# Expert down product of a routed feed-forward layer, computed as three fp32r products of split operands

**Trace summary.** The page is one execution under the profiler, slowest core; times in us unless marked ns, Lnnn a source line. Parts: engine busy times, 40 slices in busy tenths (PEclk is TensorE's granted clock), DMA queues, the critical chain, the costliest instruction groups (busy, mean ns, idle before and its releaser), DMA issues.

```text
span 999.9 us, 25313 instructions
## 1 busy us (share of the span) xinstructions
PE 762.5 (76%) x6318; PEld 700.5 (70%) x6319; DVE 591.9 (59%) x2350; ACT 518.4 (52%) x1155; POOL 602.7 (60%) x618
## 2 busy tenths in 40 slices
PE   4888988888987888421999999999999999960000
PEld 4877887887886877410999989898999999950000
DVE  4777777777777777440444444444444435427996
ACT  5667667667667666100555655555555555530000
POOL 1026667667667676772466667676766676763543
PEclk9989778779779789655999999999999999985555
DMA  4457767677777687368565666566666666619995
GB/s 123 139 168 236 234 234 240 228 229 239 234 233 239 230 259 245 115 168 221 168 198 179 203 190 197 178 200 189 196 188 197 188 183 195 197 31 423 421 421 236
DMA packets 142586, 214.70 MB, mean 215 GB/s; under 512 B 49058, under 2 KB 105644, under 8 KB 138416
## 3 DMA queue, kind: packets, MB, share of 16 engines
q1 hardware_dynamic: 109872, 134.79, 42.8%
q0 software_dynamic: 26112, 72.53, 20.2%
q10 hardware_dynamic: 6528, 6.63, 2.2%
HBM read 98.61 MB, written 119.44 MB: 218 GB/s over the span
## 4 chain that ended last, share of the span: by engine, by line
PE 41%; DMA 9%; DVE 3%; issue 2%; ACTq 1%; POOL 1%; SPq 0%; ACT 0%; POOLq 0%; DVEq 0%
PE psum L1153 19%; PE psum L1163 12%; DMA part<-parts 7%; PE psum L1142 6%; PE psum L1171 3%; DMA table<-pad_row 2%; ACTq L668 1%; DVE part L1005 1%; DVE part L1001 1%; DVE total L1011 0%; POOL table L515 0%; DMA rows<-table 0%; ACTq L135 0%; POOL parts L553 0%; PE psum L1107 0%
## 5 line engine op out<-in xcount | busy, mean ns | idle before, releaser
L553 POOL DMA_INDIRECT parts<-y,targets x288 | 283.7, 985 | 155.8 <-issue 109.0
L515 POOL DMA_INDIRECT table<-row,slot x256 | 251.3, 982 | 88.1 <-issue 84.8
L1153 PE MATMUL psum<-w_gu,x_t 128*128 x1152 | 213.0, 328 | 0.0
L982 DVE SCALAR_TENSOR_TENSOR inner<-gated,weight,psum 128x96 f32<-128x96 f32 x288 | 77.5, 311 | 189.8 <-ACT gated L682 189.8
L1153 PEld LDWEIGHTS psum<-w_gu,x_t 128*128 128x128 f32 x1152 | 184.9, 191 | 0.3
L1163 PE MATMUL psum<-w_dn,h_t 96*128 x576 | 148.4, 379 | 1.9 <-ACT h_t L695 1.9
L690 ACT COPY y<-psum 128x512 f32<-128x512 f32 x144 | 84.4, 586 | 83.8 <-PE psum L1163 81.3
L1142 PE MATMUL psum<-con,rows 128*128 128x128 f32 x576 | 88.1, 276 | 35.2 <-DMA rows<-table 32.1
L1163 PEld LDWEIGHTS psum<-w_dn,h_t 96*128 96x128 f32 x576 | 105.3, 190 | 10.3 <-issue 2.4
L676 ACT COPY x_t<-psum 128x512 f32<-128x512 f32 x144 | 85.4, 593 | 47.0 <-PE psum L1142 46.5
L1032 PE MATMUL psum<-k_t,q_t 128*128 128x256 f32 x512 | 95.5, 341 | 0.0
(11 more groups left out here) (107 smaller groups left out, 1080.4 us busy)
## 6 DMA issues: line engine op xcount, KB each, us to landing
rows<-table SPq DMA_DIRECT2D x288, 148.5 KB
parts<-zeros SPq DMA_DIRECT2D x32, 1024.0 KB
part<-parts SPq DMA_DIRECT2D x32, 1024.0 KB, 14.0
parts<-y,targets POOLq DMA_INDIRECT x288, 2.4
x_q<-x SPq DMA_DIRECT2D x32, 128.0 KB
x_r<-x SPq DMA_DIRECT2D x32, 128.0 KB
table<-row,slot POOLq DMA_INDIRECT x256
out<-done ACTq DMA_DIRECT2D x8, 512.0 KB, 14.4
```

The lines of the kernel that those rows point to most:

```text
L515: pool.indirect_dma_start(out=table[:, :], out_offset=bass.IndirectOffsetOnAxis(ap=slot[u.r][:, k:k + 1], axis=0), in_=row[u.r][:, :], in_ ...
L553: pool.indirect_dma_start(out=parts[:, :], out_offset=bass.IndirectOffsetOnAxis(ap=targets[s.r][:, i:i + 1], axis=0), in_=y[s.slot(4)][:, ...
L1153: last = pe.matmul(gu_p[s.slot(2)][:, 2 * I * i:2 * I * (i + 1)], x_t[s.slot(2)][:, i, c, :], w_gu[:, c, bass.ds(at * (2 * I), 2 * I)], st ...
```

**Timings so far.**

| what | value |
| --- | --- |
| median of 3 runs | 1005.36 us (998.66 to 1006.79) |
| profiled execution | 1001.78 us, span 999.9 us |
| TensorE busy over the span | 762.5 us (76%) |
| VectorE, ScalarE, GpSimd busy | 591.9, 518.4, 602.7 us |
| 500 to 600 us (stage B) | TensorE 98.99, VectorE 44.88, ScalarE 58.03, GpSimd 68.01 us busy, clock 1.00 |
| 200 to 250 us (stage A) | TensorE 42.44 us busy, clock 0.84 |
| down product, 500 to 870 us | 513 records, mean 379 ns |
| ScalarE activation 128x1024 (L581) | mean 1031 ns |
| chain that ended last | TensorE 41% of the span, padding of the table 2% |

**Reference program.**

```python
x = x + xattn(layernorm(x), ctx, ctx)        # 64 x 64 tokens, 32 query heads of 8, 8 key heads
x = x + ffn(layernorm(x), gate_w, w_gate, w_up, w_down)

# ffn: T = 4096 tokens, H = 256, 32 experts, top 8, INTER = 96, capacity C = 2048 per expert
probs = softmax(x @ gate_w)
w, sel = top_k(probs, 8)
w = w / sum(w)
xg = x_pad[t_slot].reshape(E, C, H)           # tokens gathered by expert
g = einsum('ech,ehi->eci', xg, w_gate)
u = einsum('ech,ehi->eci', xg, w_up)
y = einsum('eci,eih->ech', silu(g) * u, w_down)   # the down product
out = zeros.at[t_slot].add(w_slot * y)
```

**Modification.** The weights of the down product are loaded into `w_raw`. In the last three frames of stage A and behind them, ScalarE rounds them to fp32r in eight pieces of 1024 columns (`hi`), and VectorE subtracts to get the rest (`lo`, which lies where `w_raw` lies). In stage B the copy of the transposed inner tile out of PSUM writes fp32r (`h_hi`), VectorE subtracts it from PSUM (`h_lo`), and TensorE sums three fp32r products, hi·hi, hi·lo and lo·hi, in place of one float32 product.

```diff
+TERMS = ((1, 1), (1, 0), (0, 1))
+SPLIT = 4 * E
+SPLITS = NX * E // SPLIT
...
-        w_dn = sb("w_dn", [I, NX * E])
...
         sb = allocate(phase_a)
+        w_raw = sb("w_raw", [I, NX * E])
...
         sb = allocate(phase_b)
+        w_dn = [sb(f"w_dn_{x}", [I, NX * E], F32R) for x in ("lo", "hi")]
...
-        h_t = [sb(f"h_t{i}", [I, 2, P]) for i in range(2)]
+        h_t = [[sb(f"h_t_{x}{i}", [I, 2, P], F32R) for i in range(2)] for x in ("lo", "hi")]
...
+        def split_at(n):
+
+            return [slice(i * SPLIT, (i + 1) * SPLIT) for i in range(3 * n, min(3 * n + 3, SPLITS))]
...
+                if isinstance(t.q, int) and t.n >= NT:         # ScalarE, at the end of a frame
+                    if t.n == NT:
+
+                        act.wait_ge(weights_in, 16 * WEIGHTS)
+                        act.wait_ge(attended[1], NT)
+                    for p in split_at(t.n - NT):
+                        act.copy(w_dn[1][:, p], w_raw[:, p]).then_inc(w_rounded, 1)
...
-                    act.copy(h_t[h.slot(2)][:, :, :].rearrange("i k t -> i (k t)"),
-                             h_t_p[h.slot(2)][0:I, 0:2 * P]).then_inc(h_copied, 1)
+                    act.copy(h_t[1][h.slot(2)][:, :, :].rearrange("i k t -> i (k t)"),
+                             h_t_p[h.slot(2)][0:I, 0:2 * P]).then_inc(h_hi, 1)
...
+                if isinstance(t.q, int) and t.n > NT:          # VectorE, at the end of a frame
+                    split_weights(t.n - NT - 1)
+
+            def split_weights(n):
+
+                for p in split_at(n):
+                    dve.wait_ge(w_rounded, p.stop // SPLIT)
+                    dve.tensor_tensor(w_dn[0][:, p], w_raw[:, p], w_dn[1][:, p].bitcast(F32),
+                                      ALU.subtract).then_inc(w_split, 1)
...
             dve.tensor_copy(pad_f[0:1, 0:1], pad_f[0:1, 0:1]).then_inc(routed, 1)
+            split_weights(2)
             dve.wait_ge(routed, 2)
...
                     last.then_inc(inner_made, 1)
+                if h.within(NS):                               # VectorE, h = the frame one step back
+                    dve.wait_ge(h_hi, h.n + 1)
+                    if due(h.n - 1):
+                        dve.wait_ge(y_made, h.n - 1)
+                    dve.tensor_tensor(h_t[0][h.slot(2)][:, :, :].rearrange("i k t -> i (k t)"),
+                                      h_t_p[h.slot(2)][0:I, 0:2 * P],
+                                      h_t[1][h.slot(2)][:, :, :].rearrange("i k t -> i (k t)").bitcast(F32),
+                                      ALU.subtract).then_inc(h_lo, 1)
...
+            pe.wait_ge(w_split, SPLITS)
...
-                    pe.wait_ge(h_copied, b.n + 1)
+                    pe.wait_ge(h_lo, b.n + 1)
...
-                        last = pe.matmul(y_p[b.slot(2)][:, i * E:(i + 1) * E], h_t[b.slot(2)][:, i, :],
-                                         w_dn[:, bass.ds(at * E, E)], start=True, stop=True)
+                        for hx, wx in TERMS:
+                            last = pe.matmul(y_p[b.slot(2)][:, i * E:(i + 1) * E], h_t[hx][b.slot(2)][:, i, :],
+                                             w_dn[wx][:, bass.ds(at * E, E)], start=(hx, wx) == TERMS[0],
+                                             stop=(hx, wx) == TERMS[-1])
```

More of the change, by code:

```diff
@@ L191, in build @@
         sb = allocate(phase_a)
+        w_raw = sb("w_raw", [I, NX * E])
         x_q = [sb(f"x_q{i}", [P, E]) for i in range(2)]
-        x_r = [sb(f"x_r{i}", [P, E]) for i in range(2)]
         ctx_t = [sb(f"ctx_t{i}", [P, KV * D]) for i in range(2)]
@@ L204, in build @@
         probs = [sb(f"probs{i}", [P, 8, P]) for i in range(2)]
+        x_r = [sb(f"x_r{i}", [P, E]) for i in range(2)]
         inv = sb("inv", [P, KV * G])
@@ L391, in build @@
         h_turned = sem("h_turned")
-        h_copied = sem("h_copied")
+        h_hi = sem("h_hi")
+        h_lo = sem("h_lo")
+        w_rounded = sem("w_rounded")
+        w_split = sem("w_split")
         y_made = sem("y_made")
@@ L417, in load_weights @@
                                  ).then_inc(weights_in, 16)
-                sp.dma_start(w_dn[:, bass.ds(e.n * E, E)],
+                sp.dma_start(w_raw[:, bass.ds(e.n * E, E)],
                              w_down[bass.ds(e.n, 1), :, :].rearrange("o i h -> i (o h)")).then_inc(weights_in, 16)
@@ L943, in _ @@
             dve.tensor_copy(pad_f[0:1, 0:1], pad_f[0:1, 0:1]).then_inc(routed, 1)
+            split_weights(2)
             dve.wait_ge(routed, 2)
             def frame_b(s):
-                f = s.at(1)
+                f, h = s.at(1), s.at(-1)
                 if f.within(NS):
@@ L1168, in frame_b @@
                     if due(h.n - 1):
-                        pe.wait_ge(h_copied, h.n - 1)
+                        pe.wait_ge(h_lo, h.n - 1)
                     for i in range(2):
```

**After the run.** Run time went up by 1.2%.

The changed kernel took 1014.08 us in the median (1006.49 to 1025.74, 15 runs), the kernel before 1004.0 us (998.66 to 1010.98, 15 runs): ratio 1.0118, 95% interval 1.0095 to 1.0141. It is slower by 1.2%, where 986 us (974 to 1004) was forecast. The ratio is an estimate from the fast runs alone (one of the changed kernel's 15, 1025.74 us, was a slow one), so it is not the quotient of the two medians, 1.010. The profiled execution has a span of 1012.9 us, against 999.9 us before.

A forecast was written before the change was run, and what follows sets the result against it. The prediction took TensorE, 99% busy in stage B's 144 frames, as the bound, down to GpSimd's floor of 2.56 us a frame. Shorter products (-26 us) and the weight split (+7 us) gave -19 us: 986 us, range 974 to 1004.

The forecast's parts named there:

- Six fp32r products for four float32 passes: Stage B down product: six fp32r products take 0.64 to 0.73 us, saving 0.14 to 0.23 us a frame, 20 to 33 us.
- The estimate of the product's cost from stage A: fp32r products of 256 columns, eight in 1.20 us at high clock in stage A: some 0.12 us each behind the first.
- All of this lies on the path, down to a floor: Stage B: TensorE's whole saving shortens frames to 2.60 to 2.69 us, above GpSimd's two scatters at 2.56 us a frame.
- I expect it to fit with a few tenths to spare: Stage B: VectorE's added subtraction, about 0.42 us, fits between the inner tile's copy and the down product some 2 us later.
- The weight split between the stages costs 6 to 8 us: Last routing frames: added copies and subtractions put the padding back about 8 us, part regained; 6 to 8 us lost.
- The way to the other side: Stage B: low-part wait opens TensorE gaps, clock falls; a tenth at half clock costs some 40 us; slower by over 1% 0.11.
- The sum: Whole kernel: -26 us from stage B plus 7 us from the weight split gives -19 us, so 986 us.

**Why the prediction was wrong.**

**The main cause.** The products became as fast as forecast, and the gain was lost in TensorE's supply of instructions. TensorE's sequencer (the part that reads the program, works on registers and hands products to the array) waits in every frame for the low part of the inner tile, which VectorE makes behind the plain copy by a subtraction of 0.42 us; before, the copy alone was waited for. The time between the end of this wait and the product behind it fell from 0.92 to 0.29 us. In every fourth frame the sequencer must then read the next expert numbers into registers before it can hand out more work, and the array stands still: such a frame has a hole of 0.70 us; once in 16 frames, at the turn of the loop, the frame is 1.4 to 1.7 us longer. With the wait for the low part taken away, and all six products and the subtraction kept, the kernel took 991.38 us (ratio 0.991 to the kernel before) instead of 1014.08 us (ratio 1.0118), and the time from the first to the last scatter of stage B was 399.1 instead of 418.2 us. With the subtraction and the wait for it added to the old float32 product it took 1014.7 us (ratio 1.0127). With the wait kept in the changed kernel, but the reads and the register instructions ahead of the products left out, it took 979.1 us (ratio 0.9802), and no hole was left. So the 0.70 us take both, the later wait and the register work. That the sequencer is what runs late is read from this, since the profile has no rows of it.

**Six fp32r products for four float32 passes, 0.14 to 0.23 us less a frame, 20 to 33 us in all: right.** The ordinary frame fell from 2.83 to 2.67 us, 0.16 us or 144 x 0.16 = 23 us. With expert numbers read once ahead of the stage, every frame took 2.67 us, TensorE was busy 100.00 of 100 us, and the kernel took 979.1 us (ratio 0.9802). The estimate of the product's cost from stage A, about 0.12 us each, held for five of the six, which start 0.12 us apart. The second starts 0.25 us behind the first, and the first sooner behind the gate and up products. From the start of those to the start of the transposes behind the down product it was 2.17 us before and 2.02 us after.

**"All of this lies on the path, down to a floor" set by GpSimd: wrong.** This is the step that failed. It took every microsecond that TensorE saves as time saved, until GpSimd's two scatters a frame, 2.56 us, would set the pace. That floor was not reached: frames took 2.67 us at the least and 2.92 us in the mean. There was another limit that is in no row of busy time: the sequencer of TensorE. It has work of its own (register instructions, the read of twelve numbers) that was hidden only because it was ahead of the array. The kernel before showed no sign of it: with its reads and most of its register instructions taken out it took 999.54 us, ratio 0.9999.

**"I expect it to fit with a few tenths to spare", of VectorE's added subtraction: right for the data, and the wrong question.** The low part was ready 0.29 us before the down product needed it, in a frame of the changed kernel, and that product waited for it hardly at all (2.8 us in the whole page). But a later wait costs in two ways: the array needs the data, and the sequencer needs to run ahead. Only the first was reckoned. In ordinary frames 0.29 us are enough; in frames with a read they are not.

**How the holes add up.** The fourth frames exceed the ordinary ones by 0.70 us in the changed kernel, by 0.29 us without the wait, by 0.30 us with the wait but the float32 product, and by nothing before. I read the second of these so that shorter products take from what the sequencer has in hand just as a later wait does; two more register instructions a frame and more products to hand out come with them and were not separated. At the turn of the loop, once in 16 frames, the gap is larger still: frames of 3.48 us before, 4.1 to 4.4 us after. Over two turns of the loop the changed kernel took 93.38 us for 32 frames (504.67 to 598.05 us), 2.92 us a frame; before it was 92.42 us (542.47 to 634.89 us), 2.89 us. So 0.25 us a frame went into holes, 36 us over the stage, against 0.06 us, 9 us, before: 27 us of new holes against 23 us of shorter products. Of the 27 us about 19 are the fourth frames (27 of them, 0.70 us each) and about 8 the turns.

**The register instructions matter, where the wait stands was not tested.** Ahead of the gate and up products and of four of the six down products stand instructions that work out an address from the expert number. With the expert numbers fixed for nearly all tiles these were gone, with the read still in every fourth frame and the wait for the low part in its old place, and the kernel took 995.1 us (ratio 0.9914) with a hole of 0.29 us. So 0.41 us of each 0.70 us belong to these instructions. In no run does the wait stand on a matrix product: an addition to a semaphore (`settle` in the source) stands ahead of the first down product in all of them and carries it. Whether moving the wait onto the product would help is not shown. The Trainium skill, page "Advanced Engine Details and Errata", section "Sequencer Loop", says that engine instructions are pushed into a queue where they wait, while control instructions are executed by the sequencer itself. The trace fits that so far as leaving out register instructions shortened the hole from 0.70 to 0.29 us.

**The weight split between the stages costs 6 to 8 us: somewhat too high, 4.7 us.** Six subtractions of about 1.2 us stand ahead of the counting that leads to the padding, and the padding was asked for 9.0 us later, 6.9 us of it after the last attention output was scaled, where the split stands. From the scaling of the last attention output to the first request for rows it is 58.77 us, before 54.09 us: 4.7 us. So 2.2 us were regained while the padding landed. With the split moved behind the counting that stretch was 53.43 us, and the kernel took 1010.09 us (ratio 1.0074).

**The way to the other side, that the new wait opens gaps and TensorE's clock falls, ending near 1025 us: it did not fall.** It was 1.00 in the stage although TensorE was busy only 94% of it. The time ended on the other side, but by another way. The prediction had the first half of it, that the wait opens gaps, but priced them only by a slower clock.

**The sum (products, holes, split).** Forecast -26 + 7 = -19 us. Measured -23 (products) + 27 (holes) + 5 (split) = +9 us, by the profile, and 10.1 us by the medians.

**What stays open.** Moving the read ahead of the wait for the low part, into the time in which the sequencer seemed to have nothing to do, did not help (1013.07 us, ratio 1.011): the hole moved to the down product behind the read, 0.56 us and more. In that run the sequencer needed 3.86 us from one low part, through a frame's products and the read, to the next down product, more than the 2.67 us of a frame. How this splits into the read, the register instructions and the handing out of 20 products was not measured. That it counts from the low part supposes that the sequencer stopped there. The turn of the loop is not explained either. In the kernel before without its reads TensorE waited there for VectorE (6.5 us in 7 turns), which had stood idle for up to 3.4 us without a releaser, so that turn is not TensorE's sequencer alone.

**What to carry to other kernels.**

On an engine that reads addresses into registers as it goes, the time between the last wait of a frame and the moment when the engine runs dry is a resource like any other: it pays for the reads, and both a later wait and shorter work take from it. Before you put a wait later, look at how far ahead of the work its release is, not only at whether the data is in time, and look for idle time that the profile puts down to "issue" in every n-th frame. Where a late operand can't be helped, give that engine fewer register instructions to work through (leaving most out took 0.41 us off each hole here), or consume the operand a frame later (this was not tried).

**What was not expected of the hardware.**

- The read of twelve numbers is free with float32 products of 0.22 us a pass and costs 0.29 us a time with six fp32r products in their place (and two more register instructions a frame), when TensorE waits for the ScalarE copy alone as before.
- With neither reads nor register instructions ahead of the products, the gap at the turn of the loop disappeared as well (2.67 us, where the changed kernel has 4.1 to 4.4 us), although the low part was waited for. In the kernel before, taking out the same instructions left a longer frame at the turn (3.8 to 4.2 us, where it was 3.48 us), and there TensorE waited for VectorE.
- fp32r products of 96 x 128 by 256 columns start 0.12 us apart, weight loads included, but for the first, which starts 0.25 us ahead of the second.
- TensorE kept its full clock at 94% busy in stage B.
